# Moving the product with the reciprocal sums from VectorE to GpSimd in an attention and mixture-of-experts kernel

## The diff under test

The product `oT = o_raw * rsum` is issued by GpSimd instead of VectorE. It stands at the start of unit u, ahead of GpSimd's first addition of that unit, and treats unit u - 2. On VectorE it stood between two maxima, at t = 0 and t = 4 of each pair. The operands, the shapes and the waits on semaphores of the product are the same. The products of the last two units follow GpSimd's last addition.

```diff
-DIVIDE_AT = (0, 4)
...
@@ gpsimd
+                def divide(b, u):
+                    pool.wait_ge(rec_done, b * 32 + (u * 4 + 4))
+                    pool.wait_ge(ov_free, b * 8 + (u + 1))
+                    if u < 2 and not (isinstance(b, int) and b == 0):
+                        pool.wait_ge(out_done, b * 4 + (2 * u - 2))
+                    nc.gpsimd.tensor_tensor(oT[:, u // 2, half(u % 2)], o_raw[:, :], rsum[:, :], ALU.mult).then_inc(omul_done, 1)
+
                 def one(b, first, last):
                     q = 0
                     for u in range(2 * NPAIR):
                         U = b * 8 + u
+                        if u >= 2:
+                            divide(b, u - 2)
+                        elif not first:
+                            divide(b - 1, u + 6)
...
                 batches(pool, one)
+                divide(NB - 1, 6)
+                divide(NB - 1, 7)
...
@@ vector
-                def divide(b, u):
-                    dve.wait_ge(rec_done, b * 32 + (u * 4 + 4))
-                    dve.wait_ge(ov_free, b * 8 + (u + 1))
-                    if u < 2 and not (isinstance(b, int) and b == 0):
-                        dve.wait_ge(out_done, b * 4 + (2 * u - 2))
-                    nc.vector.tensor_tensor(oT[:, u // 2, half(u % 2)], o_raw[:, :], rsum[:, :], ALU.mult).then_inc(omul_done, 1)
-
...
-                            if t in DIVIDE_AT and not (first and p == 0):
-                                u = 2 * p - 2 + DIVIDE_AT.index(t)
-                                divide(b, u) if u >= 0 else divide(b - 1, u + 8)
...
                 batches(dve, one)
-                divide(NB - 1, 6)
                 for quarter in range(4):
                     invert(NB - 1, 7, quarter)
-                divide(NB - 1, 7)
```

## What the kernel has to compute

```python
# x: (8, 1024, 128), 8 heads of 64, in float32
x  = L0_attn_x
xn = _layernorm(x)
qk = xn @ W_qk + b_qk;  q, k = split(qk);  v = xn @ W_v + b_v
sim  = einsum('bihd,bjhd->bhij', q, k) * 64 ** -0.5
attn = softmax(sim)                       # exp, and division by the sum over j
o = einsum('bhij,bjhd->bihd', attn, v)
s = (layernorm(o @ W_out + b_out) + xn) * 2 ** -0.5
g = silu(moe(xn, 8 experts, top 2))
return x + s * g
```

## Where the time went without the edit

| | |
|---|---|
| median of 3 runs | 2083.64 us (2083.3 to 2086.26) |
| profiled execution, its own time | 2079.17 us |
| its span | 2077.4 us |
| busy over the span: TensorE (PE), VectorE (DVE), ScalarE (ACT), GpSimd (POOL) | 1795.8, 1420.6, 931.9, 1419.7 us |
| busy in 900 to 1200 us: PE, DVE, ACT, POOL | 279.82, 213.05, 134.11, 225.83 us |
| granted TensorE clock in 900 to 1200 us | 0.98 of full speed |
| L704, POOL additions of 128x1024 | 384 with mean 2379 ns, 64 with mean 2385 ns |
| L801, DVE maxima | 512 with mean 1215 ns |
| L679, POOL scatters | 128 with mean 991 ns |
| L849, DVE products | 64, 161.3 us in total |

### One profiled run, no edit

One profiled execution on the slowest core, in us unless ns is written; L12 is line 12 of the kernel. 1 busy time (PEld: TensorE's weight loads), 2 busy tenths in 40 slices (PEclk: granted clock), 3 DMA queues, 4 the chain that ended last, 5 costly groups with the idle time before them and its releaser, 6 DMA issues. The chain is left out here.

```text
span 2077.4 us, 35147 instructions
## 1 busy us (share of the span) xinstructions
PE 1795.8 (86%) x10549; PEld 1077.2 (52%) x10550; DVE 1420.6 (68%) x2123; ACT 931.9 (45%) x1480; POOL 1419.7 (68%) x840
## 2 busy tenths in 40 slices
PE   7579899889988998899899989998999968889850
PEld 6435455545544554455455545554555437777740
DVE  5666776776677767766777677677766535666648
ACT  4225444345444444454444444444544534555544
POOL 2159787678777877777787778777777854666643
PEclk9659999999999999999999999999999989999975
DMA  9010000000000000000000000000000013333346
GB/s 258 36 37 8 8 7 12 19 9 6 15 19 7 14 7 17 10 13 15 9 10 12 18 7 8 12 19 9 6 1 12 1 39 91 109 110 110 107 120 187
DMA packets 119933, 78.58 MB, mean 38 GB/s; under 512 B 10954, under 2 KB 113762, under 8 KB 119538
## 3 DMA queue, kind: packets, MB, share of 16 engines
q1 hardware_dynamic: 99760, 50.87, 8.8%
q0 software_dynamic: 8704, 17.91, 2.5%
q10 hardware_dynamic: 11332, 7.97, 1.2%
HBM read 44.37 MB, written 32.09 MB: 37 GB/s over the span
## 5 line engine op out<-in xcount | busy, mean ns | idle before, releaser
L704 POOL TENSOR_TENSOR psum<-psum,probs 128x1024 f32<-128x1024 f32 x384 | 913.5, 2379 | 284.1 <-ACT probs L744 267.2
L801 DVE TENSOR_REDUCE mx<-mxb 128x2 f32<-128x1024 f32 x512 | 622.1, 1215 | 439.4 <-PE mxb L926 439.3
L744 ACT ACTIVATE probs<-st 128x1024 f32<-128x1024 f32 x512 | 502.2, 1023 | 402.7 <-PE st L978 395.8
L992 PE MATMUL ov<-probs,V 128*64 128x512 f32 x2048 | 499.5, 609 | 0.0
L926 PE MATMUL mxb<-kh,qh 64*128 64x512 f32 x1024 | 240.2, 464 | 100.1 <-DVE mx L801 96.8
L842 DVE RECIPROCAL rsum<-rsum 128x128 f32<-128x128 f32 x256 | 238.9, 937 | 34.9 <-ACT rsum L757 34.9
L992 PEld LDWEIGHTS ov<-probs,V 128*64 128x64 f32 x2048 | 125.5, 137 | 243.7 <-issue 216.2
L976 PE MATMUL st<-qh,kh 64*128 64x512 f32 x1024 | 213.4, 412 | 23.6 <-DVE mrow L813 23.6
L1206 POOL DMA_INDIRECT y_scratch<-ys,xs x136 | 131.9, 970 | 123.9 <-DVE ys L1366 94.7
L978 PE MATMUL st<-mT,ones_k 64*128 64x512 f32 x1024 | 209.8, 404 | 0.0
L976 PE MATMUL st<-qh,kl 64*128 64x512 f32 x1024 | 209.8, 404 | 0.0
(11 more groups left out here) (214 smaller groups left out, 2367.4 us busy)
## 6 DMA issues: line engine op xcount, KB each, us to landing
xs<-slot_scratch SPq DMA_DIRECT2D x136, 64.5 KB, 1.9
r<-y_scratch SPq DMA_DIRECT2D x32, 256.0 KB, 3.3
xin<-in_L_attn_x SPq DMA_DIRECT2D x8, 512.0 KB, 5.6
xn_scratch<-xnorm ACTq DMA_DIRECT2D x8, 512.0 KB, 5.4
xb<-xn_scratch SPq DMA_DIRECT2D x8, 512.0 KB, 4.1
att_scratch<-y SPq DMA_DIRECT2D x8, 512.0 KB, 3.2
yq<-att_scratch SPq DMA_DIRECT2D x16, 256.0 KB
xnq<-xn_scratch SPq DMA_DIRECT2D x16, 256.0 KB
```

What stands on the lines that cost most here:

```text
L704: nc.gpsimd.tensor_tensor(psum8[:, u % 2, :], a0, probs[:, (8 * u + kt) % NP, :], ALU.add).then_inc(acc_done, 1)
L744: nc.scalar.activation(probs[:, s % NP, :], st[:, s % 2, :, :], ACT.Exp, scale=SCALE).then_inc(exp_done, 1)
L801: nc.vector.tensor_reduce(mx[:, :, m // 2, m % 2], mxb[:, :, :], AX.X, ALU.max).then_inc(mx_free, 1)
L992: last = pe.matmul(ov[head(j), :], V[:, kt, c0:c0 + DH], probs[:, s % NP, half(j)], start=(kt == 0), stop=(kt == NKT - 1))
```

## On the chip

Change in run time: -5.4%.

With the product on GpSimd the kernel takes 1971.59 us (1971.3 to 1972.58) against 2084.95 us before: a ratio of 0.9459, interval 0.9434 to 0.9484, or 113.4 us less. The profiled execution spans 1969.4 us, against 2077.4 us.

What follows compares the result with a forecast made beforehand. TensorE was taken to bound the attention stage, losing mostly to VectorE's maxima. From 2083.6 us, minus 107 us of waits and slower matmuls, plus 25 us for GpSimd's added load, gave about 2001 us, range 1972 to 2045 us.

Steps and rivals of the forecast that it cites:

- the long products hold TensorE: Attention stage: a long VectorE product beside GpSimd's additions holds back the next maximum; TensorE then stands idle for 3.21 us.
- only the long products cost: Attention stage: of 161.3 us of VectorE products, only 25 waits and slower matmuls behind them lie on TensorE's path.
- The two gains: TensorE in the attention stage: shorter waits for VectorE's maxima and fewer slower matmuls, together at most some 107 us.
- The waits: TensorE's waits for VectorE's maxima, held back by long products: 25 of together 69.6 us, to go away.
- The slower matmuls: TensorE's matmul pairs after each pause take 0.62 us in place of 0.39 us: about 25 times 1.5 us, 38 us.
- The 25 us that GpSimd was to give back: Units with three scatters fill GpSimd, about 22 us of work; ScalarE and each batch's first output product wait: 25 us lost.
- The strongest way to the other side: GpSimd's late product stalls ScalarE and TensorE, 3 us in 40 scattering units: 120 us, about 2097 us; chance of slower 0.09.

## Looking back

### Why the prediction was right but for one term

The main cause: on VectorE, the product of two SBUF operands was stretched by GpSimd's additions from 0.68 us to up to 5.36 us, held back the next maximum, and TensorE stood still for it; behind 19 of the 28 pauses it then ran for a while at half its clock. Moving the product off VectorE took away 78.8 us of TensorE's waits for the maxima (96.8 to 18.0 us) and 33.2 us of its busy time (1795.8 to 1762.6 us), together 112.0 us; the kernel took 113.4 us less (2084.95 to 1971.59 us), and the two executions that were profiled lie 108.0 us apart.

- **That the long products hold TensorE: right.** The 28 of 64 that took 2.65 us or more were each followed by a wait of TensorE for the maxima, the 36 shorter ones by none. With a useless product of the same shape put back on VectorE, beside the real one on GpSimd, the kernel took 2131.8 us: nothing waited for its result, so the cost is VectorE's time and not the order of product and copy. ScalarE's wait for the product before its copy of the outputs, 94.7 us before, still was 74.1 us after, so little of the gain can have come from it.
- **That only the long products cost: right.** With a reciprocal of 0.94 us at the same place the kernel took 1974.4 us. With one of 3.34 us, whose length doesn't depend on GpSimd, it took 2065.3 us. Before, a product of up to 2.16 us cost nothing. But how long VectorE may be held depends on the place: a 3.34 us reciprocal was followed by no wait at all nine of 62 times, and at one place of a batch one of 0.95 us already was followed by 0.25 us.
- **The two gains, forecast at 107 us and measured at 112.0: each mis-sized, in opposite directions.** The waits were read from 300 us on, 69.6 us in 25 of them; three more lie in the first batch, at 213.58, 240.81 and 266.83 us with 2.85, 3.11 and 2.85 us. The whole came to 78.8 us. The slower matmuls were put at 38 us, 1.5 us behind each of 25 pauses; measured were 33.2 us. The 1.5 us did not follow from its own figures: 3 us of pairs that take 0.62 us in place of 0.39 us lose 3 x (1 - 0.39 / 0.62) = 1.1 us. Nor does every pause slow the clock. It fell behind 19 of the 28 pauses and stayed at 1.00 over the next 6 us behind the other 9. That the total came so near is partly luck: 19 falls cost 33.2 / 19 = about 1.7 us each, an estimate.
- **The 25 us that GpSimd was to give back: the step that failed.** The forecast was that units with three scatters fill GpSimd, that ScalarE waits for it and that the first output product of a batch waits too. The first part was right: such a unit holds about 21 us of GpSimd's work (forecast about 22), and two or three of each batch ran in 21.6 us without one wait of GpSimd for an exponential. But in such a unit TensorE was busy for all or nearly all of the 21.6 us as well, so a full GpSimd made little late. ScalarE's waits for its additions went only from 6.1 to 8.5 us, and TensorE waited 2.9 us for the copy of the outputs that follows the product. The two gains together exceed the difference of the two profiled spans by 4.0 us; that is all that can have been given back, and it is less than the runs of the kernel before differ by among themselves (2083.3 to 2092.58 us). There was room for one product and little beyond it: with GpSimd's product doubled, 82.2 us more of work on it, the kernel took 1988.4 us, 16.8 us more, and the full units grew by 1.2 to 1.3 us each, almost the whole of the added 1.28 us.
- **The strongest way to the other side** was that ScalarE, and TensorE behind it, stand at the late product, 3 us in 40 units. It did not come about. ScalarE did wait for the product, 33 times and 74.1 us in all, but it was busy for only 928.8 of 1969.4 us, and TensorE hardly waited behind it. Only 35 units have three scatters, as the last batch has none.

With the 25 us left out the forecast of 2001 us would have been about 1977. The time of 1971.59 us lies at the very edge of the range of 1972 to 2045 us, 0.4 us below the bound as it is written, and not in its middle.

The Trainium skill, "SBUF — State Buffer", section "SBUF: two separate sides", says that a VectorE operation with two SBUF inputs and a GpSimd operation that reads SBUF share a port pair under an exclusive lock, and that the loser blocks for the whole instruction. The trace agrees on the blocking: a long product of the kernel before lasted through two additions and ended 0.57 us after the second, while subtractions of the same shape with one operand in PSUM took 0.74 to 0.75 us, inside GpSimd's additions too. The page also says that whichever starts first gets the pair. By the profile's starts both outcomes occur. A product that started 0.03 to 0.07 us ahead of an addition, with GpSimd idle until then, kept its 0.68 or 0.69 us: once in the kernel before, seven times with the useless product added on VectorE. But with a scatter of GpSimd still running, or ended no more than 0.02 us before, the product lost to the addition behind it seven times before and eight times with the added product, though it had started up to 0.12 us ahead of it (at 647.46 us against 647.58 us, 6.57 us long). A scatter alone did not delay the product that ran from 185.25 us for 0.68 us inside one. What decides in the mixed case is not shown.

### What to carry to other kernels

Look at the spread of one group's durations (678 to 5358 ns), not its mean: a spread on one engine that follows another engine's instructions points to a conflict, and here moving the instruction to the engine that caused it removed the conflict and left VectorE free. Then price it by what waits behind it, and count the slower matmuls behind the long pauses. Before a cost is booked for the engine that takes over, compare its work with the bottleneck's in the fullest stretch, not on average: here both took about 21.6 us of a full unit, so the first product cost next to nothing, and 82 us more on GpSimd cost 17 us.

### What the runs showed of the hardware

- A VectorE product that waits behind GpSimd mostly doesn't get its turn between two GpSimd instructions that follow each other closely. In the kernel before, 21 of 64 lasted through two additions that followed each other without a gap (4.63 to 5.36 us). With GpSimd's own product among them, they lasted through three (6.57 us). Where the gap between two additions was 0.34 to 0.43 us, the product got in between them and took 2.02 to 2.16 us (seven times). But a close follower doesn't always win: once before, and 14 times with the added product, VectorE ended its product 0.5 to 0.6 us after an instruction of GpSimd whose successor had started within 0.1 us, and the successor was then the longer one (up to 2.82 us for an addition, 1.7 to 1.8 us for GpSimd's product). What decides between the two is not shown.
- A pause's price is not fixed by its length. In the kernel before, the granted clock stayed at 1.00 behind a pause of 2.40 us at 583.63 us and fell behind one of 2.93 us at 608.45 us, but it also fell behind one of 2.40 us at 784.03 us and stayed behind one of 2.92 us at 1007.53 us. The windows behind the four, in this order of time:

```profile
585.00:587.00 2.00, 2.00 (x16) 0.98 (x14) 1.19 (x2) 1.84 (x2) 0.65 (x1) 1.00 0.00 0
609.00:612.00 3.00, 3.00 (x20) 1.95 (x18) 1.96 (x3) 1.46 (x2) 0.83 (x1) 0.65 0.00 0
785.00:787.00 2.00, 2.00 (x12) 1.57 (x10) 1.10 (x1) 0.35 (x1) 0.00 (x0) 0.50 0.00 0
1009.00:1011.00 2.00, 2.00 (x16) 0.96 (x14) 1.82 (x3) 1.92 (x2) 0.74 (x1) 1.00 0.00 0
```

  A value of 0.50 is the lower level, 1.2 GHz, and a mean of 0.65 is mostly that level; a pair of matmuls then took 0.63 us in place of 0.39 us. Of the 28 pauses before, all seven of 3.11 us or more were followed by a fall, 12 of the 20 between 2.39 and 2.94 us, and not the one of 1.08 us. Behind the added long reciprocal none of the 46 pauses of 0.82 to 1.73 us was followed by one. That is in part why its 80.9 us of pauses brought only 10.5 us of slower matmuls, and the added product's 113.1 us, with 28 pauses of 3.17 to 4.70 us that were all followed by a fall, brought 52.5 us. Pauses between 1.73 and 2.39 us did not occur.
- In the kernel after, GpSimd's product took 1.26 to 1.31 us. With the two-operand product added on VectorE some took 1.7 to 1.8 us, so GpSimd can be held up as well. That two SBUF operands are the reason for the stretching is borne out by the reciprocal (one operand) and the subtractions (one operand in PSUM), which kept their length; the same product with one operand in PSUM was not tried.
